# A bank of its own for the last gate product, and the output bias added as the mixing matrix is copied

## The edit

In the mixing of the last batch only (`at_end`), the gate's product goes to bank 7, in two halves: two of its four terms ahead of the wait for the convolution's taps, two behind the convolution. The convolution then waits for ScalarE (`z_used`) only ahead of its part in bank 6. ScalarE's two reads of the gate come behind its reads of the convolution, and VectorE's `1 + exp`, reciprocal and product for the gate come behind its scan. In every batch, `make_mix` has no bias products; the bias stands in a tile of its own on all 128 partitions, and VectorE adds it as it copies both halves of the mixing matrix.

```diff
@@ -88,7 +88,8 @@
         wg = sb("gnn_w", [P, 4, C])
         bias_rows = sb("bias_rows", [P, CONV])
         blog, convb = bias_rows[0:1, 0:DI], bias_rows[32:33, :]
-        wg_b, bout = bias_rows[64:65, 0:C], bias_rows[64:65, C:2 * C]
+        wg_b = bias_rows[64:65, 0:C]
+        bout = sb("bout", [P, C])
         wfx = sb("wfx", [P, 2, DI])
         bfx = sb("bfx", [G, DI])
         wlog = sb("wlog", [P, 2, DI])
@@ -359,6 +362,10 @@
 
         LAST_BANKS = (7, 5, 4, 3)
 
+
+        def at_end(done):
+
+            return isinstance(done, int) and done == B
 
         def to_normalise(p, s, prepare):
 
@@ -421,7 +428,7 @@
                 (w_hyout[:, 0:2, :], hyout_t[0:2 * P].rearrange(chunks, p=P)),
                 (w_hyout[:, 2:4, :], hyout_t[2 * P:].rearrange(chunks, p=P)),
                 (w_out[:, :, :], out_w_t.rearrange(chunks, p=P)),
-                (bout, out_b),
+                (bout[:, :], out_b[0, :].partition_broadcast(P)),
             ):
                 sp.dma_start(dst, src).then_inc(weights_landed, 16)
 
@@ -741,7 +748,7 @@
             v.wait_ge(weights_landed, 16 * N_WEIGHTS)
 
             v.tensor_scalar(neg_a[:, :], neg_a[:, :], 88.0, None, ALU.min).then_inc(a_log_capped, 1)
-            v.tensor_scalar(bout, bout, 1.0 / H, None, ALU.mult)
+            v.tensor_scalar(bout[:, :], bout[:, :], 1.0 / H, None, ALU.mult)
             for k in range(4):
                 v.tensor_scalar(w_hyout[:, k, :], w_hyout[:, k, :], normw[:, k:k + 1], None, ALU.mult)
             v.wait_ge(neg_a_ready, 1)
@@ -868,7 +875,8 @@
                 v.wait_ge(softplus_parts, done)
                 v.scalar_tensor_tensor(out=dt_v[:, :], in0=dt_y[:, :], scalar=0.0, in1=dt_l[:, :],
                                        op0=ALU.max, op1=ALU.add)
-                v.tensor_scalar(z_e, z_e, 1.0, None, ALU.add)
+                if not at_end(done):
+                    v.tensor_scalar(z_e, z_e, 1.0, None, ALU.add)
                 v.drain()
                 v.tensor_copy(dt_blocks[0:32, 0:G], dt_v[0:32, :])
                 v.tensor_copy(dt_blocks[32:64, G:P], dt_v[32:64, :])
@@ -876,6 +884,10 @@
                 v.drain()
 
                 v.memset(log_decay[:, 0:1], -1e30).then_inc(log_decay_ready, 1)
+                if not at_end(done):
+                    gate_silu()
+
+            def gate_silu():
                 v.reciprocal(z_e, z_e)
                 v.drain()
                 v.tensor_tensor(z_r, z_r, z_e, ALU.mult)
@@ -898,6 +910,11 @@
                 v.wait_ge(spread_psum, done)
                 v.tensor_tensor_scan(prod, bank[2][:, :], delta[:, :, :].rearrange("p h t -> p (h t)"),
                                      0.0, ALU.mult, ALU.add).then_inc(scanned, 1)
+                if at_end(done):
+                    v.wait_ge(gate_copied, 1)
+                    v.tensor_scalar(z_e, z_e, 1.0, None, ALU.add)
+                    v.drain()
+                    gate_silu()
 
             def mixing_weights(done):
 
@@ -943,7 +960,9 @@
 
             def keep_mix(done):
                 v.wait_ge(mix_psum, done)
-                v.tensor_copy(mix[:, 2:4, :], bank[6][:, :].rearrange("p (m c) -> p m c", m=2)).then_inc(mix_ready, 1)
+                for j in range(2):
+                    v.tensor_tensor(mix[:, 2 * j:2 * j + 2, :], bank[2 + 4 * j][:, :].rearrange("p (m c) -> p m c", m=2),
+                                    bout[:, :].unsqueeze(1).to_broadcast([P, 2, C]), ALU.add).then_inc(mix_ready, 1)
 
             steps = {(1, 0): (copy_sums,), (1, 2): (slice_tokens,), (2, 2): (conv_taps,), (4, 0): (decays,),
                      (5, 0): (conv_silu,), (5, 2): (scan_decays,), (6, 1): (mixing_weights,), (7, 0): (gate,),
@@ -1095,12 +1114,15 @@
 
                 act.wait_ge(zdt_psum, done)
                 nc.scalar.activation(dt_y[0:32, :], bank[6][0:32, P:P + G], ACT.Identity, bias=dt_b[0:32, 0:1])
-                nc.scalar.activation(dt_y[32:64, :], bank[6][32:64, P:P + G][:, ::-1], ACT.Identity,
-                                     bias=dt_b[32:64, 0:1])
+                last = nc.scalar.activation(dt_y[32:64, :], bank[6][32:64, P:P + G][:, ::-1], ACT.Identity,
+                                            bias=dt_b[32:64, 0:1])
+                if at_end(done):
+                    last.then_inc(z_used, 1)
                 act.drain()
                 nc.scalar.activation(dt_a[:, :], dt_y[:, :], ACT.Abs)
-                nc.scalar.activation(z_e, bank[2][0:G, :], ACT.Exp, scale=-1.0)
-                nc.scalar.activation(z_r, bank[2][0:G, :], ACT.Copy).then_inc(z_used, 1)
+                if not at_end(done):
+                    nc.scalar.activation(z_e, bank[2][0:G, :], ACT.Exp, scale=-1.0)
+                    nc.scalar.activation(z_r, bank[2][0:G, :], ACT.Copy).then_inc(z_used, 1)
                 act.drain()
                 nc.scalar.activation(dt_a[:, :], dt_a[:, :], ACT.Exp, scale=-1.0)
                 act.drain()
@@ -1116,6 +1138,10 @@
                 nc.scalar.activation(xbc[:, 0:DI], bank[2][:, :], ACT.Exp, scale=-1.0)
                 nc.scalar.activation(xbc[:, DI:CONV], bank[6][:, 0:2 * NS], ACT.Exp, scale=-1.0)
                 nc.scalar.activation(prod, bank[2][:, :], ACT.Copy).then_inc(conv_exp, 1)
+                if at_end(done):
+                    act.wait_ge(gate_psum, 1)
+                    nc.scalar.activation(z_e, bank[7][0:G, :], ACT.Exp, scale=-1.0)
+                    nc.scalar.activation(z_r, bank[7][0:G, :], ACT.Copy).then_inc(gate_copied, 1)
 
             def copy_bc(done):
                 act.wait_ge(spread_psum, done)
@@ -1137,14 +1163,8 @@
                 nc.scalar.activation(yg_t[:, :, :], bank[6][:, 0:4 * G].rearrange("p (m g) -> p m g", m=4), ACT.Copy
                                      ).then_inc(ygt_ready, 1)
 
-            def keep_mix(done):
-                act.wait_ge(mix_psum, done)
-                nc.scalar.activation(mix[:, 0:2, :], bank[2][:, :].rearrange("p (m c) -> p m c", m=2), ACT.Copy
-                                     ).then_inc(mix_ready, 1)
-
             steps = {(1, 0): (copy_sums,), (2, 0): (copy_u,), (3, 2): (softplus,), (4, 2): (exp_decays, conv_exps),
-                     (5, 2): (copy_bc,), (6, 1): (copy_xs,), (7, 0): (root_mean_square,), (7, 2): (copy_yg,),
-                     (9, 2): (keep_mix,)}
+                     (5, 2): (copy_bc,), (6, 1): (copy_xs,), (7, 0): (root_mean_square,), (7, 2): (copy_yg,)}
 
             def mix_steps(b, i, s, point):
                 for step in steps.get((2 * i + s, point), ()):
@@ -1154,8 +1174,6 @@
             exponentials(TOTAL - 1)
             keep_turned(TOTAL - 1, 1, TOTAL // 2 - 1)
             for at in sorted(steps):
-                if keep_mix in steps[at]:
-                    act.wait_ge(final_psum, TOTAL - TILES + 2)
                 for step in steps[at]:
                     step(B)
 
@@ -1334,21 +1352,35 @@
                 last.then_inc(v_psum, 1)
 
             def project_gate(done):
+                if at_end(done):
+                    pe.wait_ge(out_ready, TOTAL - TILES + 2)
+                    gate_product(range(2))
                 pe.wait_ge(v3_ready, done)
                 for k in range(4):
-                    mm(bank[6][0:G, P:P + G], w_dt[:, k, :], u_t[:, k, :], start=(k == 0), stop=(k == 3))
-                for k in range(4):
-                    last = mm(bank[2][0:G, :], u_t[:, k, :], w_in[:, k, 0:DI], start=(k == 0), stop=(k == 3))
+                    last = mm(bank[6][0:G, P:P + G], w_dt[:, k, :], u_t[:, k, :], start=(k == 0), stop=(k == 3))
+                if not at_end(done):
+                    for k in range(4):
+                        last = mm(bank[2][0:G, :], u_t[:, k, :], w_in[:, k, 0:DI], start=(k == 0), stop=(k == 3))
                 last.then_inc(zdt_psum, 1)
 
+            def gate_product(parts):
+                for k in parts:
+                    last = mm(bank[7][0:G, :], u_t[:, k, :], w_in[:, k, 0:DI], start=(k == 0), stop=(k == 3))
+                return last
+
             def convolve(done):
 
-                pe.wait_ge(z_used, done)
+                if not at_end(done):
+                    pe.wait_ge(z_used, done)
                 for dst, c0, c1 in ((bank[2][:, :], 0, DI), (bank[6][:, 0:2 * NS], DI, CONV)):
+                    if at_end(done) and c0 == DI:
+                        pe.wait_ge(z_used, done)
                     for k in range(K3):
                         mm(dst, shift[:, k, :], v3[:, k, c0:c1], start=(k == 0), stop=False)
                     last = mm(dst, ones[32:33, :], convb[:, c0:c1], start=False, stop=True)
                 last.then_inc(conv_psum, 1)
+                if at_end(done):
+                    gate_product(range(2, 4)).then_inc(gate_psum, 1)
 
             def spread(done):
 
@@ -1401,8 +1433,7 @@
                 pe.wait_ge(ot_ready, done)
                 for m in range(4):
                     dst = bank[2 if m < 2 else 6][:, m % 2 * C:(m % 2 + 1) * C]
```

(5 more changed lines are left out.)

## What the kernel has to compute

```python
x = x + gnn(adj, layernorm(x), W, b)            # max over at most 25 neighbours, then a linear layer
# ffn(layernorm(x)):
sw = softmax((x @ W_x.T + b_x) @ W_slice.T / temp)      # per head, 64 slices
st = einsum('bhnc,bhng->bhgc', fx, sw) / (snorm + 1e-5) # 64 slice tokens, 512 wide
zxbcdt = st @ in_w.T                            # gate z, convolution input xBC, step dt
xBC = silu(conv3(xBC) + conv_b); x, B, C = split(xBC)
dt = softplus(dt + dt_bias)                     # forward and backward scans over 64 tokens
y  = scan(exp(dt * -exp(A_log)), dt * B * x, C) + x * (x @ fcD.T + D)
yg = y * silu(z); yg = yg * rsqrt(mean(yg**2) + 1e-5) * norm_w
ot = yg @ hyout_w.T
out = einsum('bhgc,bhng->bhnc', ot, sw) @ out_w.T + out_b
x = x + out
```

## Baseline

| what | value |
|---|---|
| median of three runs | 4056.37 us |
| the profiled execution: its time / its span | 4053.48 us / 4051.7 us |
| mean granted TensorE clock | 0.845 |
| busy: PE / DVE / ACT / POOL | 78% / 80% / 46% / 73% |
| chain that ended last: POOL / issue / PE / DVE | 46% / 17% / 12% / 12% |
| that chain from 2740 to 2810 us | POOL sb_gathered L601 72.1%, issue 28.3% |
| last mixing, from the taps (3955.26) to the copies of the mixing matrix (4017.03) | 61.8 us |
| in it: the gate's add / reciprocal / product on VectorE | 0.41 / 3.35 / 0.68 us |
| in it: a pair of bias products, L1405, on the chain that ended last | 1.15 us, four times |
| the 16 last tiles' products, L1430 | 30.95 us from 4017.78 |

### Its profile

The page is one execution under the profiler, slowest core; times in us unless marked ns, Lnnn a source line. Parts: engine busy times, 40 slices in busy tenths (PEclk is TensorE's granted clock), DMA queues, the critical chain, the costliest instruction groups (busy, mean ns, idle before and its releaser), DMA issues.

```text
span 4051.7 us, 48982 instructions
## 1 busy us (share of the span) xinstructions
PE 3170.1 (78%) x11984; PEld 2095.3 (52%) x11984; DVE 3228.0 (80%) x5658; ACT 1847.4 (46%) x5388; POOL 2944.5 (73%) x3125
## 2 busy tenths in 40 slices
PE   3767777787878878788787877878778787888777
PEld 2544444554545545555455555556555555555555
DVE  6877778887878878888788877888787888888752
ACT  3544544554445554445454454445544455433320
POOL 6777777777777777777777777777777777777730
PEclk7888778888888888788898888888888888888997
DMA  7555555556555666556665556656565566555541
GB/s 257 179 164 180 167 181 171 173 186 214 189 177 183 203 208 196 177 184 204 199 199 185 181 191 210 186 177 201 190 209 181 186 203 203 178 177 180 182 151 51
DMA packets 338201, 751.13 MB, mean 185 GB/s; under 512 B 71371, under 2 KB 187599, under 8 KB 320528
## 3 DMA queue, kind: packets, MB, share of 16 engines
q0 software_dynamic: 147456, 402.85, 32.7%
q1 hardware_dynamic: 171408, 307.80, 21.8%
q10 hardware_dynamic: 19072, 37.50, 2.7%
HBM read 663.98 MB, written 83.89 MB: 185 GB/s over the span
## 4 chain that ended last, share of the span: by engine, by line
POOL 46%; issue 17%; PE 12%; DVE 12%; DVEq 9%; DMA 2%; ACT 1%; SPq 1%; POOLq 0%; ACTq 0%
POOL sb_gathered L601 46%; DVEq L788 7%; DVE sb_agg_f L786 2%; PE bank L1216 2%; DVE sb_pick_sel L665 2%; PE bank L1349 1%; DMA sb_gathered<-normed_table,sb_indices 1%; DVE sb_top_keys L625 1%; PE bank L1201 1%; DVE sb_keys L630 1%; PE bank L1181 1%; DVE sb_shared L889 1%; PE bank L1430 1%; PE bank L1288 1%; PE bank L1269 1%
## 5 line engine op out<-in xcount | busy, mean ns | idle before, releaser
L601 POOL DMA_INDIRECT sb_gathered<-normed_table,sb_indices x3072 | 2932.6, 955 | 956.6 <-issue 950.7
L786 DVE TENSOR_REDUCE sb_agg_f<-sb_gathered 128x256 f32<-128x6144 f32 x128 | 1367.1, 10680 | 3.2 <-DMA sb_gathered<-normed_table,sb_indices 3.1
L1216 PE MATMUL bank<-sb_pick_table,sb_pick_sel 128*128 128x256 f32 x4096 | 920.4, 383 | 3.8 <-DMA sb_pick_table<-normed_table 3.8
L1216 PEld LDWEIGHTS bank<-sb_pick_table,sb_pick_sel 128*128 128x128 f32 x4096 | 770.1, 190 | 199.2 <-issue 96.3
L1014 ACT ACTIVATE sb_mask<-sb_adj_t 128x2048 bf16<-128x2048 int32 x128 | 504.1, 3938 | 101.3 <-ACT sb_swt_out L1034 70.0
L1057 ACT ACTIVATE sb_h_t<-bank 128x512 f32<-128x512 f32 x128 | 76.4, 597 | 1035.6 <-PE bank L1264 1035.6
L1269 PE MATMUL bank<-sb_gnn_w,sb_h_t 128*128 128x256 f32 x1024 | 391.4, 549 | 87.8 <-ACT sb_h_t L1057 87.8
L1264 PE MATMUL bank<-sb_ident,sb_agg_f 128*128 128x128 f32 x256 | 68.2, 357 | 383.0 <-DVE sb_agg_f L790 382.9
L1269 PEld LDWEIGHTS bank<-sb_gnn_w,sb_h_t 128*128 128x128 f32 x1024 | 268.4, 275 | 176.7 <-ACT sb_h_t L1057 126.9
L1023 ACT ACTIVATE sb_expo<-bank,sb_head_neg 128x64 f32<-128x64 f32 x1024 | 304.2, 327 | 91.2 <-DVE sb_head_neg L761 90.9
L1201 PE MATMUL bank<-sb_sw,sb_xn 128*128 128x512 f32 x512 | 323.4, 768 | 0.0
(11 more groups left out here) (207 smaller groups left out, 4245.0 us busy)
## 6 DMA issues: line engine op xcount, KB each, us to landing
sb_adj_t<-in_adj SPq DMA_DIRECT2D x128, 1024.0 KB
sb_gathered<-normed_table,sb_indices POOLq DMA_INDIRECT x3072
turned_weights<-sb_swt_out ACTq DMA_DIRECT2D x128, 256.0 KB, 2.6
sb_sw_cur<-turned_weights SPq DMA_DIRECT2D x112, 256.0 KB, 3.9
sb_x_t<-in_x SPq DMA_DIRECT2D x128, 128.0 KB
sb_xn_t<-normed_table SPq DMA_DIRECT2D x128, 128.0 KB, 3.2
sb_pick_table<-normed_table SPq DMA_DIRECT2D x8, 2048.0 KB, 10.2
x_rows<-sb_x SPq DMA_DIRECT2D x128, 128.0 KB, 1.9
```

The source lines that it names most:

```text
L601: pool.indirect_dma_start(out=gathered[:, s, k * C:(k + 1) * C], out_offset=None, in_=tables[own], in_offset=bass.IndirectOffsetOnAxis(ap= ...
L786: v.tensor_reduce(agg_f[:, :], gathered[:, s, :].rearrange("p (k c) -> p c k", k=GATHERS), AX_X, ALU.max).then_inc(gather_free, 1)
L1216: last = mm(bank[4][:, C:2 * C], pick_sel[:, j, :], pick_table[:, j, :], start=(j == 0), stop=(j == TILES - 1))
```

## Expected

Bound by GpSimd's gathers through most of the run, the kernel gains only at the end: 4.8 + 3.9 = 8.7 us, against about 1.9 us for the clock; 7.4 us was taken, giving 4049 us, range 4044 to 4054.5.

## Measured

The kernel needs nearly the same time, 0.3% less.

The changed kernel takes 4043.6 us, the median of nine runs (4037.38 to 4052.03), against 4055.49 us for the kernel before on the same occasions (nine runs, 4051.89 to 4061.02). The ratio is 0.997, with a 95% interval of 0.9961 to 0.9978: faster by 0.3%, 11.9 us.

What follows compares the result with a forecast made beforehand.

Steps and rivals of the forecast that it cites:

- Where the kernel is bound: Seven earlier mixings: bias products and the 0.69 us add lie beside GpSimd's gathers and move nothing; only the end changes.
- The bank of the gate's product: Last mixing: convolution starts 7.2 us earlier, 0.4 us and 2.0 us come back, leaving a gain of 4.8 us.
- The mixing product: End: four bias pairs of 1.15 us leave the chain, 4.6 us; VectorE's second copy returns 0.69 us; gain 3.9 us.
- TensorE's clock: Final products: the rise keeps its distance from the mixing product's start, 3.9 us more at half rate, giving back about 1.9 us.
- a small gain from a denser convolution: Last mixing: a denser TensorE in the convolution could win a little instead; no size of its own given.
- The rival of the prediction: Final products never leave half rate: 56 us instead of 30.95, time 4072 us; slower by over 0.2% was given 0.04.

## Review

### Why the prediction was wrong

The prediction was 4049 us (7.4 us less than before), likeliest within 0.2%, with 4044 to 4054.5 us as its range. Measured were 4043.6 us, 11.9 us and 0.3% less, just past the fast end. The last mixing is the token mixer of the last batch, which runs alone at the end. Behind its taps (VectorE's products for the convolution) the traces show 13.0 us less, in two pairs of traces alike. One product of the code makes two records in the trace, called a pair below.

**The main cause of the gain is time taken out of the chain behind the taps, about as much by each part of the change: the gate's own bank takes out 5.1 us, and the removal of the one-row bias products 4.9 us (5.48 in the mixing product, the product with the output matrix, less 0.59 for the copies behind it). TensorE's clock gives the other 3.05 us, because the final products start at full rate; of these each part alone gave only 0.9 to 1.0, and the two together all.** With the bank part alone the kernel took 4048.66 us, with the bias part alone 4047.92 us, against 4055.81 us before; their stretches behind the taps are 90.5 and 90.5 us against 96.4 before and 83.4 with both.

**Where the kernel is bound: held, as far as the executions can tell.** The prediction said that only the end can move, since GpSimd's gathers set the time of the earlier batches. The two stretches behind the taps differ by 13.0 us and the medians by 11.9, with an interval of 8.9 to 15.8. The stretch behind the taps taken off the median leaves 3957 to 3961 us for each of the six kernels, in no order by the bias (3960 and 3957 without bias products, 3958 to 3961 with them). So a gain or cost in the seven earlier mixings is below some 4 us, and is not settled any closer.

**The bank of the gate's product: held.** Predicted were 7.2 us for the earlier convolution, 0.4 back for the second half of the gate's product and 2.0 back for the gate's work on VectorE behind the scan: 4.8. Measured were 7.29, 0.49 and 1.81, and 0.12 in the convolution itself: 5.11. With the bank part alone the same 5.1 us appear (47.4 us from taps to mixing product against 52.5).

**The mixing product: right mechanism, size too small.** The prediction priced the bias products at 1.15 us each, four of them off the chain, 4.6 us. The product went from 9.30 to 3.82 us, by 5.48. What it did not price is the pairs that stay: they took 1.15 us too, as long as they stood between one-row pairs. With each bias product widened to 128 rows a pair took 0.85 us at the same half rate. So taking out the bias pairs also made the four that stay cheaper, by 0.9 us in sum (from 9.30 - 4.6 = 4.7 to 3.8). The extra cost of VectorE's second copy came to 0.59 us instead of 0.69.

**TensorE's clock: this step failed, with the wrong sign.** The prediction let the rise to full clock keep its distance of some 16 us from the start of the mixing product, so that a shorter product would leave 3.9 us more of the final ones at half rate, 1.9 us back. Instead the rise came 4.3 and 4.1 us behind that start in the two traces of the kernel after, before the first final product; these ran at full clock from the start and took 27.9 us in place of 31.0, 3.05 us gained. That is 4.9 us of the 6.2 us by which the sum of the prediction's terms (4.8 + 3.9 - 1.9 = 6.8 us) falls short of the 13.0 us behind the taps; the mixing product is 0.9 of the rest and the bank 0.3. The prediction took 7.4 us and not 6.8, for a small gain from a denser convolution that it did not work out.

Why it rose so early was tested. Before, TensorE is busy for 9.27 of the 9.30 us of the mixing product, and the granted clock stays at 0.50, that is 1.2 GHz, in both traces. With the same products, the bias ones over 128 rows instead of one, the clock rises in the mixing product, 6.0 us behind its start (4.0 with the gate's bank too), and the final products take 27.9 us. With the gate's bank and one-row bias products the clock stays at 0.50 through the mixing product, and the final ones take 30.1. So the one-row products, by their rows or by the spacing that comes with them, kept the clock from rising in the mixing product, which was busy all the same. The prediction's error was to carry the 16 us of the kernel before over to a kernel without them. The Trainium skill, TensorE: Matmul & The Clock Gate, section "What's actually happening", says that "the default state is throttled, and activity releases the throttle". The trace agrees that the clock rises behind busy stretches, but 9.27 us of busy TensorE with one-row products did not release it. One-row products are not the only ones of this kind: right ahead of the mixing product TensorE is busy for 7.1 us with 128-row products of 64 columns, and the clock stays at 0.50 there in all eight traces.

The gate's bank moves the rise too. Compared between kernels that differ in the bank alone, the rise comes nearer to the start of the mixing product with it in all three cases: 14.5 us instead of 16.2 with one-row bias products, 4.0 instead of 6.0 with 128-row ones, and 4.3 and 4.1 instead of 9.3 without any. The last fall of the clock ahead of it moved from 14.0 or 14.1 us behind the start of the taps to 7.1 to 7.3, four traces each. With the bias part alone, one trace, the rise missed the start of the final products by 4.1 us, and they took 29.9 us, one us less than before. So in these traces the change has its 3.05 us only with both parts; the bias part alone gave 4.9 us and 1.0.

What remains open is what the clock answers to. The wide bias products change two things, the rows and the spacing (0.85 us a pair instead of 1.15), and no run separates them. Nor does any run show how the bank's earlier convolution moves the rise. The same section of that page of the Trainium skill calls the number of products ahead of the rise run-variable; the traces do not show that here, as in the two kernels traced twice the rise repeats within 0.2 us.

**The rival of the prediction**, final products at half rate to their end and 4072 us, did not happen in any of the eight traces; the latest rise came 6.2 us into them.

### What to carry to other kernels

A bias added by a product with one row of ones costs more than its own place on the chain: here it slowed the full products beside it (1.15 against 0.85 us for each product) and TensorE stayed at half rate through 9.3 busy microseconds and into the loop behind, where 128-row products in its place let the clock rise. Where a copy out of PSUM follows anyway, adding the bias there is cheap (0.59 us here for two adds on one engine in place of two parallel copies). And when a change alters what TensorE does right ahead of a long loop of products, ask at which clock that loop will start before summing durations: the times read before the change hold at the clock and beside the neighbours that the products had then. Even the new bank, more than 40 us ahead of the loop, moved the rise against the start of the mixing product, by 1.8 to 5 us.

### What the runs showed of the hardware that was not expected

- PE counts as busy in one-row products (9.27 of 9.30 us), and the granted clock stays at 0.50 all the while, in three traces of three. With 128 rows in their place it rose within the mixing product, in two of two.
- Busy 128-row products of 64 columns, 7.1 us of them, leave it at 0.50 as well, in eight of eight.
- At half rate an fp32 product of 256 columns (a pair of records) takes 1.15 us where one-row and 128-row weights alternate and 0.85 us where all have 128 rows; at full clock it takes 0.43 us with 128 rows.
- The final products, 128 records, take 27.9 us when they start at full clock (four traces of four) and 29.9 to 31.0 us when they do not (four of four): up to 10% of a loop that no edit had touched.
- The part ahead of the last mixing differs by up to 15 us between two executions of one kernel (taps at 3966.78 and 3951.71), the part behind it by less than 0.1 us.
